# Upper head tiles as two half tiles of 64 edges, 128 head groups in 25 chunks, one bias product per unit

**Trace summary.** The page is one execution under the profiler, slowest core; times in us unless marked ns, Lnnn a source line. Parts: engine busy times, 40 slices in busy tenths (PEclk is TensorE's granted clock), DMA queues, the critical chain, the costliest instruction groups (busy, mean ns, idle before and its releaser), DMA issues.

```text
span 1428.3 us, 43252 instructions
## 1 busy us (share of the span) xinstructions
PE 1249.5 (87%) x14428; PEld 889.1 (62%) x14428; DVE 1050.1 (74%) x4431; ACT 766.4 (54%) x2346; POOL 1035.4 (72%) x1077
## 2 busy tenths in 40 slices
PE   3578699998999989999899999998999889998966
PEld 2355466666767667666665676675675666776754
DVE  5797678989776887779868876866777758667345
ACT  7836355656563465545635664564554556555331
POOL 7777777777777777777777777777776676776750
PEclk9557899999999999999999999999999999999987
DMA  6466765555555555555443344343343333433430
GB/s 200 123 189 183 202 169 165 163 162 160 168 164 165 160 166 162 161 164 160 118 110 103 110 117 115 104 115 99 110 113 102 101 110 91 112 111 103 114 85 26
DMA packets 218237, 191.19 MB, mean 134 GB/s; under 512 B 25410, under 2 KB 183600, under 8 KB 218016
## 3 DMA queue, kind: packets, MB, share of 16 engines
q1 hardware_dynamic: 182292, 116.05, 27.7%
q0 software_dynamic: 34272, 70.26, 18.5%
q10 hardware_dynamic: 1452, 2.10, 0.5%
HBM read 181.90 MB, written 6.40 MB: 132 GB/s over the span
## 4 chain that ended last, share of the span: by engine, by line
PE 45%; DVE 19%; SPq 10%; DMA 9%; ACT 8%; issue 6%; DVEq 2%; ACTq 1%; POOL 0%
PE chunk_ps L1638 11%; PE tile_ps L1623 11%; SPq L696 7%; DMA head_attr<-in_attr_dram 5%; DVE lanes L1103 5%; DMA out_dram<-x 3%; PE near_ps L1598 3%; PE dense_ps L1658 3%; PE dense_ps L1685 3%; DVE keys L1106 3%; DVE big L1117 3%; PE dense_ps L1675 3%; PE group_ps L1588 2%; SPq L703 2%; PE near_ps L1610 2%
## 5 line engine op out<-in xcount | busy, mean ns | idle before, releaser
L800 POOL DMA_INDIRECT rows<-in_x_dram,src_s x1071 | 1034.2, 966 | 346.2 <-issue 312.8
L1623 PE MATMUL tile_ps<-keys,lanes 128*128 128x392 bf16 (+3 forms) x2124 | 393.8, 318 | 68.0 <-DVE keys L1106 41.5
L1386 ACT ACTIVATE big<-tile_ps 128x294 f32 (+3 forms) x708 | 303.8, 459 | 201.6 <-PE tile_ps L1623 172.7
L1103 DVE TENSOR_SCALAR lanes<-ramp,lane_t,parts_t 128x128 bf16<-128x128 f16 x1476 | 387.3, 332 | 2.2 <-PE tile_ps L1623 1.7
L1361 ACT ACTIVATE weighted<-onehot,weight_s 128x32 f32<-128x32 f32 x1072 | 256.1, 310 | 245.0 <-DVE onehot L874 219.0
L1638 PE MATMUL chunk_ps<-big 128*64 128x128 f32 x4508 | 328.9, 283 | 0.2 <-issue 0.2
L1623 PEld LDWEIGHTS tile_ps<-keys,lanes 128*128 128x128 bf16 x2124 | 176.0, 99 | 223.3 <-DVE keys L1106 85.2
L1638 PEld LDWEIGHTS chunk_ps<-big 128*64 128x64 f32 x4508 | 241.4, 137 | 88.5 <-issue 88.0
L1117 DVE TENSOR_TENSOR big<-big,tile_ps 128x98 f32 x469 | 153.3, 327 | 95.2 <-ACT big L1386 85.8
L1127 DVE TENSOR_TENSOR area<-area,group_ps 128x128 f32 (+11 forms) x268 | 86.3, 322 | 168.3 <-PE group_ps L1588 166.2
L1370 ACT ACTIVATE staged<-near_ps 128x256 f32<-128x256 f32 (+1 forms) x268 | 112.7, 420 | 158.0 <-PE near_ps L1610 149.6
(11 more groups left out here) (205 smaller groups left out, 1065.7 us busy)
## 6 DMA issues: line engine op xcount, KB each, us to landing
attr_sb<-in_attr_dram SPq DMA_DIRECT2D x1036, 64.0 KB
head_attr<-in_attr_dram SPq DMA_DIRECT2D x123, 256.0 KB
rows<-in_x_dram,src_s POOLq DMA_INDIRECT x1071
big<-in_x_dram SPq DMA_DIRECT2D x13, 448.0 KB
out_dram<-x SPq DMA_DIRECT2D x30, 192.0 KB
attr_sb<-in_attr_dram SPq DMA_DIRECT2D x8, 256.0 KB
plane_i<-in_dst_dram ACTq DMA_DIRECT2D x1, 780.0 KB
plane_i<-in_src_dram SPq DMA_DIRECT2D x1, 780.0 KB, 6.8
```

Source lines behind the costliest of these rows:

```text
L800: pool.indirect_dma_start(rows[:, i % ROWS_RING, c, :], None, x, bass.IndirectOffsetOnAxis(ap=src_s[:, i, c:c + 1], axis=0)).then_inc(gath ...
L1103: V.tensor_scalar(lanes[:, k % TILE_RING, r, :], ramp[:, 0:P], lane_t[:, g, s:s + 1], parts_t[:, r, g, s:s + 1], ALU.is_equal, ALU.mult)
L1386: S.activation(A[:, half_of[c], :, bass.ds(at + (node + skip), n - skip)], product[:, :, skip:n], ACT.Copy).then_inc(tile_copied, 1)
L1623: ins = T.matmul(tile_ps[v % TILE_BANKS][:, 0:n * BLOCKS], lanes[:, k % TILE_RING, r, :], keys[:, k % TILE_RING, node * BLOCKS:(node + n) ...
```

**Starting point.**

- time, median of 3 (us): 1430.05 (1425.13 to 1433.96)
- profiled execution, time / span (us): 1430.15 / 1428.3
- PE busy (us): 1249.5 (87%)
- PE weight load busy (us): 889.1 (62%)
- DVE busy (us): 1050.1 (74%)
- ACT busy (us): 766.4 (54%)
- POOL busy (us): 1035.4 (72%)
- gathers on POOL: 1071
- HBM read (MB): 181.90
- chain that ended last: PE 45%, DVE 19%, SP queue 10%, DMA 9%, ACT 8%

**Task.**

```python
def gnn(x, src, dst, val, w, b):            # layer 0
    msgs = val[:, None] * (x @ w)[src]
    return relu(segment_sum(msgs, dst) + b)

def mlp(x, dst, edge_attr, W1, b1, W2, b2): # layer 1
    out = concatenate([x, segment_sum(edge_attr, dst)], axis=1)
    return relu(out @ W1.T + b1) @ W2.T + b2

x = layernorm(x + gnn(x, src, dst, weight, w0, b0))
x = layernorm(x + mlp(x, dst, edge_attr, W1, b1, W2, b2))
```

**Patch.**

- The head has 128 groups (512 tiles) instead of 123, the sparse part 263 slots instead of 268. The head is cut into 25 chunks of nearly even length instead of 23.
- A tile whose range would be over 5 nodes is a pair of half tiles, partitions 0 to 63 and 64 to 127, each with its own first node and its own range (4 or 5 nodes, in the last two groups 6). The products of the two halves go to two banks in turn. The first node of each half is added by VectorE.
- The three lane instructions of a tile become one `scalar_tensor_tensor` of 3 x 128.
- The bias of a dense unit is one product of up to 384 columns instead of one per block of 128.
- The head's tables are turned by products on TensorE instead of copies on ScalarE; a table of first nodes per half tile is made in the setup. No tile is placed in the last 16 slots (before 10); the schedule's rate of tiles on VectorE is 3.6 (before 3.0). The second layer's output has the buffer `hT`, so that the wait for a store moves from `norm_0` to `relu` and `norm_1`.

```diff
-HEAD = 123
+HEAD = 128
-OVERHANG = 9
+OVERHANG = 6
 TILE_NODES = 22.5
+HALF_TILE_NODES = 12.4
-LAST_TILES = 10
+LAST_TILES = 16
...
+    SPLIT = next(g for g in range(HEAD) if most_nodes(TILE_NODES, g) > HALF)
+    def nodes_of(t):
+        return most_nodes(HALF_TILE_NODES if split(t) else TILE_NODES, t // SLOTS)
...
-        half = w if w <= HALF else -(-w // 2)
-        return [(0, half)] + ([(half, w - half)] if w > half else [])
+        first = w if w <= HALF else -(-w // 2)
+        spans = [(0, first)] + ([(first, w - first)] if w > first else [])
+        return [(rows_at, node, n) for rows_at in range(2 if split(t) else 1) for node, n in spans]
+    def paired(t):
+        return split(t) and nodes_of(t) <= HALF
...
     def lane_cost(t):
-        return 1.0 + nodes_of_tile(t) * BLOCKS / 3840
+        return (1.4 if split(t) else 1.1) + nodes_of(t) * BLOCKS / 3840
     PAIR_COST = 0.245
-    LANE_SHARE = 3.0
+    LANE_SHARE = 3.6
...
             def make_keys(k):
-                for r in range(PARTS):
-                    V.tensor_scalar(lanes[:, k % TILE_RING, r, :], ramp[:, 0:P], lane_t[:, g, s:s + 1],
-                                    parts_t[:, r, g, s:s + 1], ALU.is_equal, ALU.mult)
+                V.scalar_tensor_tensor(lanes[:, k % TILE_RING, :, :],
+                                       ramp[:, 0:P].unsqueeze(1).to_broadcast([P, PARTS, P]), lane_t[:, g, s:s + 1],
+                                       parts_t[:, :, g, s:s + 1].to_broadcast([P, PARTS, P]), ALU.is_equal, ALU.mult)
...
             def add_tile(k, at):
+                for piece, (rows_at, _, _) in enumerate(pieces(t)):
+                    v = first_piece[k] + piece
+                    if not adds_of_piece[v]:
+                        continue
+                    to = A[:, half_of[chunk_of[t]], :, bass.ds(at[rows_at], 1)].rearrange("p h a -> p (h a)")
+                    dve.wait_ge(tile_copied, v + 1)
+                    wait(dve, tile_added, adds_of_piece[v] - 1)
+                    V.tensor_tensor(to, to, tile_ps[v % TILE_BANKS][:, 0:BLOCKS], ALU.add).then_inc(tile_added, 1)
...
             def tile(k):
-                    for r in range(PARTS):
-                        ins = T.matmul(tile_ps[v % TILE_BANKS][:, 0:n * BLOCKS], lanes[:, k % TILE_RING, r, :],
-                                       keys[:, k % TILE_RING, node * BLOCKS:(node + n) * BLOCKS], start=(r == 0),
-                                       stop=(r == PARTS - 1))
-                    ins.then_inc(tile_ready, 1)
+                    if rows_at == 0 or not paired(tile_seq[k]):
+                        banks = [first_piece[k] + piece + at for at in range(2 if paired(tile_seq[k]) else 1)]
...
+                        for r in range(PARTS):
+                            for at, v in enumerate(banks, rows_at):
+                                edges = slice(at * P // 2, (at + 1) * P // 2) if split(tile_seq[k]) else slice(0, P)
+                                ins = T.matmul(tile_ps[v % TILE_BANKS][:, 0:n * BLOCKS],
+                                               lanes[edges, k % TILE_RING, r, :],
+                                               keys[edges, k % TILE_RING, node * BLOCKS:(node + n) * BLOCKS],
+                                               start=(r == 0), stop=(r == PARTS - 1))
+                                if r == PARTS - 1:
+                                    ins.then_inc(tile_ready, 1)
...
             def z(u):
+                T.matmul(u.ps[0][:, 0:u.nb * P], unit_rows[:, :], bias_of_blocks(0, u.nb), start=True, stop=False)
                 for c in range(u.nb):
                     to = u.ps[0][:, c * P:(c + 1) * P]
-                    T.matmul(to, unit_rows[:, :], bias_parts[:, 0, :], start=True, stop=False)
```

More of the change, by code:

```diff
@@ L129, in home, with chunks_of @@
         return at if at < BOUND else BOUND + (at - BOUND) % RS
[L132 to L140, removed]
+    def chunks_of(reach):
+        firsts = [0]
+        for t in range(1, TILES + 1):
+            lo, hi = firsts[-1] / SLOTS, t / SLOTS
+            nodes = middle(hi) - middle(lo)
+            edges = (hi - lo) * GROUP
+            slack = 4.0 * sqrt(edges) * (2 * N / E) * (hi * GROUP / E) + 1.5
+            if nodes + slack > reach:
+                firsts.append(t - 1)
+        return [*firsts, TILES]
+    chunk_first = min((chunks_of(REACH - 0.25 * k) for k in range(64)),
+                      key=lambda firsts: (len(firsts), -min(b - a for a, b in zip(firsts, firsts[1:]))))
     CHUNKS = len(chunk_first) - 1
@@ L144, in pieces @@
     def pieces(t):
-        w = nodes_of_tile(t)
-        half = w if w <= HALF else -(-w // 2)
-        return [(0, half)] + ([(half, w - half)] if w > half else [])
-    COUNT = max(nodes_of_tile(t) for t in range(TILES)) * BLOCKS
+        w = nodes_of(t)
+        first = w if w <= HALF else -(-w // 2)
[3 more added lines that the diff above has]
+        return split(t) and nodes_of(t) <= HALF
+    COUNT = max(nodes_of(t) for t in range(TILES)) * BLOCKS
     assert COUNT <= OVERHANG * BLOCKS and CHUNK <= A_HALF
@@ L174, in tile_cost @@
     def tile_cost(t):
-        return sum(PARTS * (0.03 + n * BLOCKS / 2400) for _, n in pieces(t))
+        return sum(PARTS * (0.03 + n * BLOCKS / 2400) for rows_at, _, n in pieces(t) if not (rows_at and paired(t)))
     def lane_cost(t):
-        return 1.0 + nodes_of_tile(t) * BLOCKS / 3840
+        return (1.4 if split(t) else 1.1) + nodes_of(t) * BLOCKS / 3840
     PAIR_COST = 0.245
-    LANE_SHARE = 3.0
+    LANE_SHARE = 3.6
     X_PARTS = BLOCKS // X_LOAD
@@ L255, in build @@
         products_freeing[c] = max(same, default=0)
-    first_piece, added_through, last_place = [0], [], {}
+    first_piece, added_through, last_place, adds_of_piece = [0], [], {}, []
     for k, t in enumerate(tile_seq):
         first_piece.append(first_piece[-1] + len(pieces(t)))
-        added_through.append((added_through[-1] if k else 0) + (0 if starts_chunk(t) else 1))
+        added = added_through[-1] if k else 0
+        for rows_at, node, _ in pieces(t):
+            adds = node == 0 and (rows_at == 1 or not starts_chunk(t))
+            added += 1 if adds else 0
+            adds_of_piece.append(added if adds else 0)
+        added_through.append(added)
         last_place[chunk_of[t]] = k
-    place_of_piece = [k for k, t in enumerate(tile_seq) for _ in pieces(t)]
     first_of_half = {min(k for k, t in enumerate(tile_seq) if half_of[chunk_of[t]] == half): 2 - half for half in range(2)}
@@ L516, in build @@
         head_dst_kept = sem("head_dst_kept")
+        head_cast = sem("head_cast")
+        turn_ready = sem("turn_ready")
+        head_turned = sem("head_turned")
+        halves_spread = sem("halves_spread")
+        halves_kept = sem("halves_kept")
         chunk_base_kept = sem("chunk_base_kept")
@@ L670, in shift_for @@
                 if kept.get(half, (None,))[0] != t // 4:
-                    kept[half] = t // 4, loaded(engine, shift_i, t // 4 * 4, 4, REACH)
-                return kept[half][1][t % 4]
+                    kept[half] = t // 4, [loaded(engine, shift_i[rows_at], t // 4 * 4, 4, REACH)
+                                          for rows_at in range(2 if split(t) else 1)]
+                return [registers[t % 4] for registers in kept[half][1]]
             return shift_for
@@ L860, in _ @@
             V.tensor_scalar(spot[:, 9:10], spot[:, 0:1], 1.0, None, ALU.is_ge)
+            for r in range(SLOTS):
+                V.tensor_scalar(spot[:, 10 + r:11 + r], spot[:, 1:2], float(SLOTS), float(r), ALU.mult, ALU.add)
+            V.tensor_scalar(spot[:, 14:15], spot[:, 0:1], float(ROWS), None, ALU.is_equal)
             step(V.tensor_scalar(row0[:, :], iota[:, :], 0.0, spot[:, 3:4], ALU.mult, ALU.add))
             V.tensor_tensor(spot[:, 7:8], spot[:, 8:9], spot[:, 9:10], ALU.mult)
+            V.tensor_tensor(spot[:, 15:16], spot[:, 14:15], spot[:, 3:4], ALU.subtract)
             V.tensor_scalar(unit_rows[:, :], iota[:, :], 0.0, spot[:, 4:5], ALU.mult, ALU.add)
@@ L943, in find_locals, with make_turn @@
                 step(V.tensor_scalar(place_s[:, EARLY:NS], place_s[:, EARLY:NS], spot[:, 1:2], None, ALU.add))
+            def make_turn():
+                for r in range(SLOTS):
+                    V.tensor_scalar(turn[:, r, :], iota[:, :], spot[:, 10 + r:11 + r], None, ALU.is_equal)
+                V.tensor_scalar(half_rows[:, 0, :], iota[:, :], float(ROWS), spot[:, 15:16], ALU.is_ge, ALU.mult)
+                step(V.tensor_scalar(half_rows[:, 1, :], iota[:, :], float(ROWS), spot[:, 15:16], ALU.is_lt, ALU.mult))
+                for k in range(2):
+                    ins = V.tensor_scalar(half_rows[:, k, :], half_rows[:, k, :], spot[:, 3:4], None, ALU.add)
+                ins.then_inc(turn_ready, 1)
@@ new lines, in cast_head, with keep_halves @@
+            def cast_head():
+                dve.wait_ge(src_loaded, 32)
```

(97 more changed lines are left out.)

89 lines of the change are left out of this document (44 added, 45 removed).

**Predicted.** GpSimd's gathers were taken to bound the body, with PE nearly level. 25 us off GpSimd's path and 7 us of the 30.6 us of buffer waits gave 1430 - 32 = 1398 us, range 1376 to 1428 us.

**Effect.** New time over old: 1.0502, so slower.

The changed kernel takes 1501.04 us (median of 4 runs, 1498.70 to 1507.12) against 1430.93 us before: a ratio of 1.0502 (95% interval 1.0455 to 1.0548), 5% slower. The forecast was 1398 us. Its profiled execution took 1502.12 us, with a span of 1500.3 us.

What follows compares the result with a forecast made beforehand.

Steps and rivals of the forecast that it cites:

- has no new limit, and ScalarE has room: VectorE gives up two of three lane instructions per tile, gains some 250 additions; neither it nor ScalarE was to limit.
- The sum for PE: PE's busy time: upper tiles 238 to 182 us, two more chunks cost 29, groups and bias save 10; near 35 lower.
- enough to follow GpSimd: PE, near 35 us lower, was to keep up with GpSimd's gathers, made 25 us shorter.
- The sum for VectorE: Lane instructions on VectorE: 100 us or more back from 387 us, against some 250 additions of 0.33 us (82 us).
- the halves run side by side: The two row halves of upper tiles overlap on PE, taking about 182 us instead of 238; no profile row showed it.
- The strongest case for a slower kernel: Row halves run one after the other, PE becomes the only limit, time near 1500 us; chance of slower 0.13.
- the bad case: Upper tiles on PE with halves one after the other: about 348 us, 110 us more.
- The two further chunks: Added chunk products on PE: 2 x 196 x 0.073 = 29 us more.
- GpSimd's gathers as the pace: GpSimd's gathers set the body's pace at 1.26 us each, four per slot, with PE nearly level.
- The five groups: Five groups fewer are 20 gathers fewer on GpSimd: 25 us off the path, if PE keeps up.

**Why the prediction was wrong.**

**The main cause.** Each half tile got an addition of its own on VectorE, which has to follow ScalarE's copy of that half and has to precede the next use of its PSUM bank (a PSUM bank is where PE leaves a product). With four banks and two taken by every pair, the third tile of a slot (a slot is the work beside one gathered group) waits for the first tile's copies and both its additions. The kernel took 1501.04 us, 70 us more than before. Without the 236 additions of second halves it took 1436.45 us; with as many additions between constants put in their places, 1436.43 us. So 65 of the 70 us come from the waits that these additions make, with the lower clock that follows them; the 59.2 us of work that the stand-ins put on VectorE cost nothing that can be measured. With the same additions and no slot that holds three such tiles it took 1458.11 us. With whole tiles and all else as changed it took 1430.05 us, the time before. Whole tiles in two pieces also fill two banks each, and slots with three of them took 5.9 us, against 8.08 us with half tiles; so it is not the count of banks alone.

**The step that failed** is the sentence on VectorE that it "has no new limit, and ScalarE has room". It was worked out from sums of busy time, and the sums did not matter: VectorE ended at 72% of the span and ScalarE at 54%. What counted was the order of a copy, an addition and a bank. The rows of the kernel before named it already: 24.4 us of PE's idle time before tiles ended with an addition. The change added a second addition to every such tile, and this wait grew to 83.5 us; without the second additions it was 18.8 us. VectorE's own wait for copies is no measure of the loss: it was 85.8 us before and 170.3 us after, but 190.1 us in the kernel without second additions, which took 65 us less.

**The sum for PE failed too.** PE was to end 35 us lower, "enough to follow GpSimd". It ended 29 us higher, which goes with the lower clock: without the second additions, with the same number of products and nearly as little half clock as before (31 against 29 us), PE was busy 1249.3 us, against 1249.5 us before. So even then nothing of the 35 us came. The products of tiles took 38 us less (355.9 us, against 393.8), where the sum had 56: its 238 us for the upper tiles were added from rows by form that overlap in time (these rows add to 410.5 us for all tiles, together they take 393.8). The sum also left out the products that turn the head's tables, 10 us. The rest was not broken down. No run came near 1398 us, and even the one without second additions had GpSimd wait 51.6 us for PE, against 30.6 us before.

**The sum for VectorE was wrong as well,** though it was not the cause. One lane instruction of 3 x 128 took 0.608 us where three took 0.79 us together (387.3 / 492): 387.3 us became 311.4, 76 us less instead of 100 or more. The additions grew from 153.3 to 239.1 us, 86 us, near the 82 us forecast. Together that is 10 us more instead of less, and VectorE's whole busy time rose by 28 us.

**Right: the halves run side by side.** The strongest case for a slower kernel was that they would not, with a time near 1500 us. The time came out there, for another reason. A pair of 490 columns took 0.278 us, a whole product of 490 columns 0.260 us; without the second additions, with little time at half clock, the pair took 0.260 us as well (100.0 / 384). All half tiles together took 106.6 + 69.4 + 17.2 = 193 us where 182 were forecast and 348 were the bad case, one half after the other. The Trainium skill, "TensorEngine Tiling (Array Packing)", section "Key Properties", says that tiles in different places of the array work in parallel; the trace agrees with its 0.278 us. The two further chunks cost 31 us where 29 were forecast, the bias products fell from 39.5 to 19.8 us.

**Right in kind, and then lost: GpSimd's gathers as the pace.** The forecast took GpSimd's gathers as what sets the time, if PE keeps up. The five groups took 20 us off these gathers and the gaps between them (25 forecast). But GpSimd's wait for PE to give back row buffers went from 30.6 to 136.9 us. Whether PE keeps up has to be asked slot by slot: the buffers hold five groups, a slot at GpSimd's pace is four gathers of 1.26 us, 5.0 us, and 32 slots took 8.08 us. Even without the half tiles the gathers' gain does not arrive: with whole tiles and 128 groups GpSimd waited 61.9 us for PE, whose busy time rose by 35 us, and the time was that of before.

**The head and the half tiles need each other for the loss.** With half tiles and the 123 groups of before the kernel took 1442.90 us, 58 us less than with 128, though its 32 slots of three such tiles were as long (7.86 us). There the slots between were emptier: 4.12 us without tiles, against 4.35. The reading that fits is that the long slots make the loss and that the head of 128 took away the slots that could have absorbed them; it is not shown by a run of its own. How much of these 58 us goes to the chunks and how much to the tiles was not tried.

**The lower clock.** PE's stalls were followed by its lower clock: half clock for 116 us of the body (the main loop without its first and last slots) against 29 before, and 18 of the 24 stretches at half clock begin in slots with three half-tiled tiles. The body's 69 us are 41 us more idle time of PE and 28 us more busy time; as the same products take PE 29 us less without the second additions, the busy part is put down to the clock. With products of constants in 18 of the 32 long slots the kernel took 1489.20 us and the half clock 65 us, so that 12 us of the loss probably came back from the clock, with intervals that still overlap. The kernel with at most two such tiles per slot kept 109 us of half clock though its PE was no more idle than before (87 us), and its body's 26 us over that of before are all busy time of PE; why the clock fell there as often was not tried.

The Trainium skill, the same page, section "PSUM Bottleneck", warns that tiling speeds up TensorE but not the emptying of PSUM. The traces agree: from whole tiles to half tiles, with 128 groups in both, PE's work on tiles fell from 420.6 to 364.7 us, and ScalarE's copies of tiles rose from 327.8 to 372.3 us. But here the copies were not what cost the time: without the second additions they took as long (373.3 us).

**What to carry to other kernels.**

When one product becomes two that run together, count the buffers that they take at once and every step that must be passed before a buffer is free again; busy shares of 54% and 72% do not rule out a chain that passes both engines per tile. A schedule that packs tiles by the sum of their costs has to know the depth of the bank ring and the steps that free a bank too: in a ring for two tiles the third waits for the first one's way through both engines. Rows by form can overlap in time, so take a saving from the time of the whole line. And a saving on the engine that sets the pace is worth what its partner can follow in every slot, so look at the longest slots and not at the mean.

**What the runs showed of the hardware.**

- Two products of 64 rows in different halves of the array took together what one product of 128 rows takes: 0.260 us for 490 columns (100.0 / 384 and 53.1 / 204, both in the kernel without second additions). In the changed kernel, with more of the pairs at half clock, the pair took 0.278 us.
- After a wait of 4.03 us PE did six products in 1.41 us that take 0.80 us otherwise: the granted clock was 0.50, the level of 1.2 GHz. A long wait can so cost a second time.
- 59.2 us of additions, put into VectorE's program where nobody waits for them, changed the time by nothing that can be measured, in a kernel whose VectorE is busy for over 70% of the span.
- An addition of 98 columns took 0.331 us from a bank into the matrix A, and 0.251 us between constants into a buffer of its own. Which of the differences, the bank or the layout of A, makes the 0.08 us was not tried.
